# Layer 0's causal triangle: added on VectorE ahead of the row maximum, in place of a product on TensorE

### What does this kernel compute?

```
q     = rmsnorm(x @ Wqa) @ Wqb            # 16 heads, 128 plain + 64 rotary columns
ckv   = x @ Wkva                          # 64 shared latent columns + 64 rotary columns
k, v  = rmsnorm(ckv[:64]) @ Wkvb, per head
attn  = einsum('bhqd,bhkd->bhqk', query, key) * scale
attn  = where(column > row, -inf, attn)   # the causal mask
attn  = softmax(attn, axis=-1)
out   = einsum('bhqk,bhkd->bhqd', attn, v) @ Wo
```

### Which lines change?

In layer 0 the fourth product of each head goes, and the third product closes the accumulation. Ahead of each unit's row maximum VectorE adds the triangle to the diagonal blocks of both heads in PSUM, in place, in one instruction of 128 x 256 elements (the bf16 mask is read once for each head), and the maximum waits for it through a semaphore. Layer 1 keeps its products.

```diff
+        s_masked = sem("diagonal_blocks_masked")
...
                 for j in range(2):
                     h = 2 * pair + j
                     o = ps[:, j, :] if n % 2 == 0 else ps[:, 2, bass.ts(j, 256)]
-                    three(o[:, 0:width], qh0[:, n // 8 % 2, h, q], ql0[:, n // 8 % 2, h, q], kTh[:, keys], kTl[:, keys], True, False)
-                    last = mm(o[:, bass.ts(i, P)], identb[:], mask[:], False, True)
+                    last = three(o[:, 0:width], qh0[:, n // 8 % 2, h, q], ql0[:, n // 8 % 2, h, q], kTh[:, keys], kTl[:, keys], True, True)
                 last.then_inc(a0.scores, 1)
...
                 width = kw(unit0(n)[2])
                 dve.wait_ge(a0.scores, n + 1)
                 o = ps[:, 0:2, :] if n % 2 == 0 else ps[:, 2, :].rearrange("p (j n) -> p j n", j=2)
+                diagonal = o[:, :, bass.ts(unit0(n)[2], P)]
+                nc.vector.tensor_tensor(diagonal, diagonal, mask[:].unsqueeze(1).broadcast_to([P, 2, P]), ALU.add).then_inc(s_masked, 1)
+                dve.wait_ge(s_masked, n + 1)
                 nc.vector.tensor_reduce(negm[:, n % 4, :], o[:, :, 0:width], axis=AX.X, op=ALU.max, negate=True).then_inc(a0.negmax, 1)
```

### Where does the old version spend its time?

The page is one execution under the profiler, slowest core; times in us unless marked ns, Lnnn a source line. Parts: engine busy times, 40 slices in busy tenths (PEclk is TensorE's granted clock), DMA queues, the critical chain, the costliest instruction groups (busy, mean ns, idle before and its releaser), DMA issues.

```text
span 1441.4 us, 28560 instructions
## 1 busy us (share of the span) xinstructions
PE 1303.4 (90%) x10154; PEld 1092.1 (76%) x10154; DVE 992.3 (69%) x1906; ACT 881.4 (61%) x2349; POOL 734.4 (51%) x893
## 2 busy tenths in 40 slices
PE   5458999999999997996999999999999999988995
PEld 5347887887888885665888888888888888875664
DVE  2625666666666685666787878888877878875664
ACT  5235665665666674555576667676767666675654
POOL 0165877686787741545344434433443444443665
PEclk9678999999999998998999999999999999998998
DMA  7110111201011002001000100001000000000000
GB/s 270 44 52 23 60 24 38 67 19 42 16 24 45 16 9 81 1 1 48 0 1 2 70 2 1 1 4 68 1 1 1 24 1 2 1 1 1 14 18 29
DMA packets 14266, 40.50 MB, mean 28 GB/s; under 512 B 2992, under 2 KB 7600, under 8 KB 12976
## 3 DMA queue, kind: packets, MB, share of 16 engines
q1 hardware_dynamic: 14128, 38.69, 8.6%
HBM read 28.20 MB, written 2.10 MB: 21 GB/s over the span
## 4 chain that ended last, share of the span: by engine, by line
PE 78%; DVE 8%; ACT 5%; issue 5%; POOL 3%; DMA 1%; ACTq 0%; SPq 0%; POOLq 0%; DVEq 0%
PE ps L913 67%; PE ps L1005 5%; PE ps L1115 2%; PE ps L1140 2%; ACT y L485 1%; PE ps L1025 1%; DVE fhf L713 1%; DVE ft L707 1%; POOL fhl L525 1%; DVE bnst L474 1%; DMA lraw<-in_wlora 1%; ACT fhh L620 1%; DVE p L1646 1%; ACT fsig L652 0%; DVE y L686 0%
## 5 line engine op out<-in xcount | busy, mean ns | idle before, releaser
L1495 DVE TENSOR_TENSOR pTl<-ps,pTh 128x1024 f16<-128x1024 f32 (+3 forms) x128 | 105.4, 823 | 130.9 <-ACT pTh L1250 130.9
L525 POOL TENSOR_TENSOR fhl<-fhf,fhh 128x512 fp32r<-128x512 f32 x64 | 81.6, 1275 | 144.4 <-ACT fhh L620 144.2
L830 POOL TENSOR_TENSOR swp<-swp,sinq 64x1024 f32<-64x1024 f32 x31 | 75.8, 2446 | 141.5 <-DMA swp<-qf 141.5
L1232 ACT ACTIVATE E<-ps,negm 128x512 f32<-128x512 f32 (+3 forms) x256 | 132.4, 528 | 3.0 <-DVE negm L1489 2.9
L1312 ACT ACTIVATE E<-ps,negm 128x128 f32<-128x128 f32 (+3 forms) x256 | 133.0, 533 | 0.0
L1250 ACT ACTIVATE pTh<-ps 128x1024 f16<-128x1024 f32 (+3 forms) x128 | 90.2, 704 | 64.1 <-PE ps L1005 61.5
L1489 DVE TENSOR_REDUCE negm<-ps 128x2 f32<-128x1024 f32 (+3 forms) x128 | 104.7, 818 | 30.3 <-PE ps L913 27.6
L913 PE MATMUL ps<-mask,identb 128*128 128x128 bf16 x512 | 118.0, 231 | 0.0
L913 PE MATMUL ps<-fxh,wug 128*128 128x512 f16 x256 | 103.1, 403 | 14.3 <-DVE fhf L713 14.2
L1632 DVE TENSOR_REDUCE negm<-ps 128x2 f32<-128x256 f32 (+3 forms) x128 | 104.6, 818 | 14.2 <-PE ps L913 13.8
L870 POOL TENSOR_TENSOR rfin<-oss,rl 128x2 f32<-128x2 f32 x64 | 14.7, 230 | 194.8 <-ACT osq L1345 194.8
(11 more groups left out here) (247 smaller groups left out, 5102.2 us busy)
## 6 DMA issues: line engine op xcount, KB each, us to landing
swp<-qf SPq DMA_DIRECT2D x64, 128.0 KB, 2.3
wraw<-in_ffn SPq DMA_DIRECT2D x8, 768.0 KB, 4.5
raw<-in_w1qkv SPq DMA_DIRECT2D x4, 1024.0 KB, 4.8
rawabs<-in_ffn_abs SPq DMA_DIRECT2D x3, 1024.0 KB, 14.9
xraw<-in_xT SPq DMA_DIRECT2D x1, 2048.0 KB, 7.8
rawqn<-in_w0qn SPq DMA_DIRECT2D x4, 512.0 KB, 3.8
rawo<-in_w0o SPq DMA_DIRECT2D x4, 512.0 KB, 5.1
y<-in_x SPq DMA_DIRECT2D x1, 2048.0 KB, 13.0
```

The source lines that it names most:

```text
L525: nc.gpsimd.tensor_tensor(fhl[:, e], fhf[:, e % 2], r(fhh[:, e]), ALU.subtract).then_inc(f.hl, 1)
L830: nc.gpsimd.tensor_tensor(swp[64:128, w], swp[64:128, w], sinq[64:128, :].unsqueeze(1).broadcast_to([64, 2, S]), ALU.mult).then_inc(s_rope ...
L1232: last = nc.scalar.activation(E0[:, n % 2, j, 0:kw(i)], o[:, 0:kw(i)], ACT.Exp, bias=negm[:, n % 4, j:j + 1], accum_out=lsum[:, n % 8, j:j ...
L1495: nc.vector.tensor_tensor(pTl0[:, n % 3, :, 0:width], o[:, :, 0:width], pTh0[:, n % 3, :, 0:width], ALU.subtract).then_inc(a0.tpl, 1)
```

### What were the times without the change?

| what | value |
|---|---|
| time, median of 3 runs (lowest to highest) | 1438.97 us (1436.44 to 1440.08) |
| time of the profiled execution | 1443.18 us |
| its span in the trace | 1441.4 us |
| PE busy over the span | 1303.4 us, 90% |
| VectorE busy | 992.3 us, 69% |
| ScalarE busy | 881.4 us, 61% |
| GpSimd busy | 734.4 us, 51% |
| PE's share of the chain that ended last | 78% |
| VectorE's share of that chain | 8% |
| identity-by-mask products, both layers | 512, 118.0 us busy, 231 ns each |
| row maxima of layer 0 | 128, from 86.9 to 543.1 us of the span |

### What happened to the run time?

The kernel needs nearly the same time, 0.31% more.

The kernel with the change takes 1442.51 us (median of 20 runs, 1438.17 to 1450.81) against 1438.01 us before (median of 20 runs, 1434.94 to 1442.32). The ratio is 1.0031, 95% interval 1.0021 to 1.0040: slower by about 4.5 us, where 21 us faster was forecast.

A forecast was written before the change was run, and what follows sets the result against it. The prediction took TensorE (PE) to bound layer 0's attention: 31 us saved by removing mask products, less about 10 us given back at the projection, made 21 us net, so 1418 us, range 1403 to 1436.

The forecast's parts named there:

- PE bounds the stage, being busy 39.58 of 40 us: Layer 0's attention: TensorE sets the pace, busy 39.58 of 40 us at full granted clock, against VectorE's 27.20 us.
- A mask product costs 0.12 us of pace, 31 us in all: Layer 0's 256 mask products: each costs 0.03 + 0.09 us of PE pace, so removing them saves 31 us.
- All of it lies on the engine that sets the end: Layer 0's attention stage: the whole 31 us saved on PE was claimed to shorten the engine that sets the end.
- The addition with its wait takes 0.47 us, 60 us in all, and fits on average: VectorE ahead of row maxima: 128 additions at 0.47 us, 60 us; busy time rises from 27.2 of 40 to about 33 of 37.
- About 10 us are given back at the projection: Bank 2's projection: odd-unit additions delay the exponential it waits for, returning a third of the saving, about 10 us.
- The strongest way to the other side, 1453 us, by VectorE falling behind in odd units: Additions delay 64 projections and half the other slots: 96 x 0.47 = 45 us against 31 saved; slower overall given 0.12.

### Why was the prediction wrong?

The main cause: in the odd units VectorE's addition lies on a loop of waits that paces the stage as closely as PE's own work did, and what PE saves is spent waiting for that loop. The stage works through 128 units of two heads' scores. Even units are wide (512 or 384 columns of keys), odd ones narrow (128 or 256), and once in every pair of units PE projects the queries of a later head into PSUM bank 2, which the odd unit's scores use as well. The loop runs from one projection over the transposes of the exponentials, ACT's copy of their high half, VectorE's subtraction for their low half, the addition, the row maximum and the exponential of the odd unit to the next projection, which waits for that exponential. In one pair of units it took 6.64 us with no masking at all and 7.12 us with the addition, while PE's unbroken work before the change took 6.93 us. Moving the mask to VectorE in the even units alone made the kernel 6.6 us faster (1431.56 us); in the odd units alone it made it 2.2 us slower (1440.30 us); in both, 4.5 us slower (1442.51 us against 1438.01).

- *PE bounds the stage, being busy 39.58 of 40 us.* True of the time before only by a narrow margin. In three of every four pairs of units the projection already started 0.10 us after the end of the exponential it waits for, and in one of these PE had been idle for 0.42 us. A busy share near 100% says that PE is on a longest path, not that a second path is far behind. The Trainium skill, page "Perfetto Trace Analysis", section "Identifying the Most-Contended Engine", calls matmul busy time a poor measure of how close a kernel is to its roofline, because pipelined instructions look smaller in the trace. Here it was a poor measure too, but the listed time was the larger one: a mask product was listed with 231 ns and was worth 0.10 to 0.12 us.
- *A mask product costs 0.12 us of pace, 31 us in all.* Nearly right. A narrow unit's scores, from first product to first transpose, went from 0.91 us (373.54 to 374.45) to 0.71 us (373.66 to 374.37): 0.20 us for two products, 0.10 each. In a wide unit 0.12 us holds: the product's own 0.04 us (368.44 to 368.48 before), and 0.31 us for the one behind it (368.48 to 368.79) where 0.23 do without it (368.56 to 368.79 after). With 128 of each that is 28 us.
- *All of it lies on the engine that sets the end.* This is the step that failed. With the products gone and nothing put in their place (the kernel then leaves the mask out) it took 1427.19 us: 11 us came back, not 31. The other 17 of the 28 us are waits. Some of the products had stood in front of a wait already; and in eight units of the steady part, where PE's steps got 1.30 us shorter, its waits grew by 0.43 us. There every projection now waited for its exponential, because VectorE and ACT, not PE, closed the loop.
- *The addition with its wait takes 0.47 us, 60 us in all, and fits on average.* The duration was right: 426 ns, and 0.46 us from its start to the maximum's. That it fits on average was right as well (VectorE busy 30.72 of 40 us) and did not matter. The idle time stands ahead of the wide units' low half, where it waits for ACT; ahead of the narrowest low half it was 2.8 us in 32 times before and 0.0 after. Between the kernel with neither products nor additions and the one with additions lie 1442.5 - 1427.2 = 15.3 us.
- *About 10 us are given back at the projection.* The right place, and an undersized term: 17 of PE's 28 us did not come back even without an addition, and the additions took another 15.3. So 28 - 17 - 15 leaves the 4 us on the slow side; this is a ledger of the times measured, not a second test of them.
- *The strongest way to the other side, 1453 us, by VectorE falling behind in odd units.* This is what happened, at a smaller size: the additions cost 15 us where this way charged 45. It charged every odd addition in full, while one pair in four had slack for all of it (there the maximum was done 0.99 us before the exponential started, and still 0.52 us with the addition), and it charged half of the even ones, which had room.

The Trainium skill, same page, section "Optimization Strategy", says that the same gap repeating on the engine that should be saturated can mean too little SBUF or PSUM for the next tile. The trace fits it without showing it: the gap ahead of the projection (0.40 us in one pair of units after the change, 33.5 us in all) is a wait for a bank that holds the odd scores and the projection in turn. No run here gave the projection another bank or a later place, or took the two weight-preparing steps that stand on the loop ahead of the addition (0.78 us, 374.02 to 374.80) off it, so what that would be worth stays open.

### What carries over to other kernels?

When work moves off an engine that is 99% busy, look for the wait on that engine that ends latest, and follow it once around to itself: the lengths of that loop and of the engine's own work, not the busy shares, say how much can come back. An addition on an engine with 30% idle time is free only where the idle time stands; here there was room for it in the wide units and it lay on the loop in three of four narrow ones, so a change worth having in half of the units was lost by being made in all. Two runs that do only half of it, each to one class of units, show that at once.

### What did the runs show of the hardware that was not expected?

An in-place addition on PSUM, f32 with a bf16 operand read from SBUF with a repeated axis, costs 426 ns for 128 x 256, as much as the f16 subtraction of that size (419 ns before, 415 after), and the row maximum waiting for it on the same engine starts 0.03 us after its end. A short bf16 product costs more through the matmul behind it than by its own 0.04 us: with it between two heads of a narrow unit the second head's first matmul holds PE for 0.20 us, without it 0.12 us (373.94 to 374.14 before, 374.02 to 374.14 after).
